# A fused convolution, attention and mixture-of-experts block on one core: key turning and key maximum moved ahead of the last scores, half of the norms moved to GpSimd

## The edit

In the list of jobs and in TensorE's program, the turning of the keys (KT0, KT1) goes ahead of the last two scores jobs (S2, S3), with the local output (O0) between them. VectorE takes the key maximum right after the last shift of q, and ScalarE raises the keys between its third and fourth pair of score exponentials. Four of the eight norms of each image are computed by GpSimd, ahead of `residual`, with semaphores of their own. The sum of two columns of `ksum` becomes a reduction of one operand.

```diff
--- before.py
+++ after.py
@@ -685,7 +685,7 @@
 
             ORDER = [(2, "PT0"), (1, "EKT0"), (1, "EKT1"), (0, "HT0"), (0, "HT1"), (1, "QST0"), (1, "QST1"), (2, "PT1"),
                      (0, "QK0"), (0, "QK1"), (1, "S0"), (1, "S1"), (1, "CTX"), (2, "PT2"), (2, "PT3"), (0, "QK2"), (0, "QK3"),
-                     (1, "S2"), (1, "S3"), (2, "O0"), (1, "V0"), (1, "MIX"), (0, "KT0"), (0, "KT1"), (2, "Y0"), (2, "Y1")]
+                     (0, "KT0"), (2, "O0"), (0, "KT1"), (1, "S2"), (1, "S3"), (1, "V0"), (1, "MIX"), (2, "Y0"), (2, "Y1")]
             JOBS = [[name for part, name in ORDER if part == which] for which in range(3)]
             PART = {name: part for part, name in ORDER}
 
@@ -693,7 +693,7 @@
             BY_DVE = [["QK0", "QK1", "QK2", "QK3"], ["S0", "S1", "CTX", "S2", "S3", "MIX"], ["Y0", "Y1"]]
             S = {name: sem("a_" + name) for name in
                  ("done0", "done1", "done2", "act_read0", "act_read1", "act_read2", "dve_read0", "dve_read1", "dve_read2", "bordered",
-                  "ht_ready", "kv_ready", "kmax_ready", "ek_ready", "u_ready", "q_exp", "q_inv", "qs_ready",
+                  "ht_ready0", "ht_ready1", "kv_ready", "kmax_ready", "ek_ready", "u_ready", "q_exp", "q_inv", "qs_ready",
                   "s_shift", "s_exp", "s_inv", "s_ready", "down_added", "chain")}
 
             def w(eng, name, count):
@@ -732,7 +732,7 @@
                     new, now, old = image(0), image(1), image(2)
 
                     def turn_h(name, c):
-                        w(pe, "ht_ready", 2 * new + c + 1)
+                        w(pe, f"ht_ready{c}", new + 1)
                         for j in range(CT):
                             ins = pe.transpose(bank(n, name)[:, j * P:(j + 1) * P], ht[new % 2][:, c * CT + j, :], ident)
                         return ins
@@ -850,13 +850,13 @@
                     job("PT3", turn_weights, 3)
                     job("QK2", q_and_k, 2)
                     job("QK3", q_and_k, 3)
+                    job("KT0", turn_keys, 0)
+                    job("O0", local)
+                    job("KT1", turn_keys, 1)
                     job("S2", scores, 2)
                     job("S3", scores, 3)
-                    job("O0", local)
                     job("V0", turn_values)
                     job("MIX", mix)
-                    job("KT0", turn_keys, 0)
-                    job("KT1", turn_keys, 1)
                     job("Y0", result, 0)
                     job("Y1", result, 1)
                 for n in range(-1, BATCH + 1):
@@ -976,23 +976,31 @@
                         q_exp(1)
                     if old is not None:
                         local_out()
-                    if now is not None:
-                        weights(2)
-                        weights(3)
                     if new is not None:
                         q_exp(2)
                         q_exp(3)
                     if now is not None:
-                        values_out()
+                        weights(2)
                     if new is not None:
                         keys_raised(0)
                         keys_raised(1)
+                    if now is not None:
+                        weights(3)
+                        values_out()
+                    if new is not None:
                         q0_out(0)
                         q0_out(1)
                 for n in range(-1, BATCH + 1):
                     step(n, at_step(n))
 
             def pool_program(pool, between):
+                def norm_second(i):
+                    if i >= 2:
+                        done(pool, "HT1", i - 2)
+                    for j in range(CT, BT):
+                        t = i * BT + j
+                        ins = pool.tensor_scalar(ht[i % 2][:, j, :], tok[:, t, :], sc_c[:, t:t + 1], sc_d[:, t:t + 1], ALU.mult, ALU.add)
+                    ins.then_inc(S["ht_ready1"], 1)
 
                 def step(n, image):
                     new, now, old = image(0), image(1), image(2)
@@ -1029,6 +1037,8 @@
                         own = tok[:, old * BT:(old + 1) * BT, :]
                         pool.tensor_tensor(own, own, res[:, old * BT:(old + 1) * BT, :], ALU.add).then_inc(added, 1)
 
+                    if n + 2 < BATCH:
+                        norm_second(n + 2)
                     if now is not None:
                         residual()
                     if old is not None and n < BATCH - 1:
@@ -1051,6 +1061,7 @@
                         if n >= BATCH - 1:
                             add_down()
                         add_result()
+                norm_second(0)
                 for n in range(-1, BATCH + 1):
                     step(n, at_step(n))
 
@@ -1077,13 +1088,13 @@
                     chain[0] += 1
                     dve.wait_ge(S["chain"], chain[0])
 
-                def norm(i, c):
+                def norm(i):
                     if i >= 2:
-                        done(dve, f"HT{c}", i - 2)
-                    for j in range(c * CT, (c + 1) * CT):
+                        done(dve, "HT0", i - 2)
+                    for j in range(CT):
                         t = i * BT + j
                         ins = dve.tensor_scalar(ht[i % 2][:, j, :], tok[:, t, :], sc_c[:, t:t + 1], sc_d[:, t:t + 1], ALU.mult, ALU.add)
-                    ins.then_inc(S["ht_ready"], 1)
+                    ins.then_inc(S["ht_ready0"], 1)
 
                 def step(n, image):
                     new, now, old = image(0), image(1), image(2)
@@ -1120,7 +1131,7 @@
 
                     def k_scale():
                         w(dve, "ek_ready", 2 * now + 2)
-                        link(dve.tensor_tensor(kinv[:, :], ksum[:, 0:1], ksum[:, 1:2], ALU.add))
+                        link(dve.tensor_reduce(kinv[:, :], ksum[:, :], AX.X, ALU.add))
                         link(dve.reciprocal(kinv[:, :], kinv[:, :]))
                         link(dve.scalar_tensor_tensor(kinv[:, :], kinv[:, :], linear_rows[:, 0:1], local_rows[:, :], ALU.mult, ALU.add))
 
@@ -1182,6 +1193,7 @@
                     if new is not None:
                         q_shift(2)
                         q_shift(3)
+                        k_max()
                     if now is not None:
                         scores_in(2)
                         scores_in(3)
@@ -1195,11 +1207,8 @@
                     if new is not None:
                         q_sum(2)
                         q_sum(3)
-                    if new is not None:
-                        k_max()
                     if n + 2 < BATCH:
-                        norm(n + 2, 0)
-                        norm(n + 2, 1)
+                        norm(n + 2)
                     if old is not None:
                         add(0)
                         stats(0)
@@ -1207,8 +1216,7 @@
                         if n == BATCH - 1:
                             scales_of_first()
                         stats(1)
-                norm(0, 0)
-                norm(0, 1)
+                norm(0)
                 for n in range(-1, BATCH + 1):
                     step(n, at_step(n))
```

## The computation

```python
h = layer_norm(x, norm1_g, norm1_b)
q = h @ Wq.T
kv = h @ Wkv.T                       # k = v = kv
# head 0: local attention, windows of 32 tokens and their two neighbours
# heads 1 to 7: linear attention
qs = softmax(q, axis=-1) * d ** (-0.5)
ks = softmax(k, axis=-2)             # over all tokens of the image
ctx = einsum('bhnd,bhne->bhde', ks, v)
out = einsum('bhnd,bhde->bhne', qs, ctx)
y = concat(local, out) @ Wproj.T + bproj
x = x + y
```

## Baseline

| what | value |
| --- | --- |
| median of 3 executions | 822.0 us (820.73 to 827.14) |
| profiled execution, its time and its span | 822.85 us, 821.0 us |
| granted TensorE clock, mean | 0.952 |
| busy PE, DVE, ACT, POOL over the span | 719.9, 588.2, 472.4, 429.3 us |
| 160 to 345 us (attention): PE, DVE, ACT, POOL busy | 151.0, 144.4, 125.4, 99.9 us of 185 |
| the same stretch: granted clock | 0.90 |

### Profiler output for the unedited kernel

One profiled execution on the slowest core, in us unless ns is written; L12 is line 12 of the kernel. 1 busy time (PEld: TensorE's weight loads), 2 busy tenths in 40 slices (PEclk: granted clock), 3 DMA queues, 4 the chain that ended last, 5 costly groups with the idle time before them and its releaser, 6 DMA issues.

```text
span 821.0 us, 19643 instructions
## 1 busy us (share of the span) xinstructions
PE 719.9 (88%) x5127; PEld 605.0 (74%) x5127; DVE 588.2 (72%) x1937; ACT 472.4 (58%) x1270; POOL 429.3 (52%) x486
## 2 busy tenths in 40 slices
PE   3899999377888888886999999999989999999992
PEld 1333343167877777775889898999989999999992
DVE  4698898756888888748677766646535656688885
ACT  4445542156777677655665545676665555566661
POOL 1111111025356666665377775777777764466663
PEclk9999999778999999989899989999999999999996
DMA  7211120110000000000211112432323422356664
GB/s 204 98 60 52 60 68 0 68 69 1 2 2 2 1 2 2 1 1 1 77 50 53 54 53 70 103 86 83 86 73 92 109 80 67 115 150 176 178 187 131
DMA packets 55940, 56.77 MB, mean 69 GB/s; under 512 B 10132, under 2 KB 47524, under 8 KB 55460
## 3 DMA queue, kind: packets, MB, share of 16 engines
q1 hardware_dynamic: 46272, 37.82, 16.7%
q0 software_dynamic: 8448, 17.45, 6.3%
q10 hardware_dynamic: 1124, 0.34, 0.2%
HBM read 32.89 MB, written 22.69 MB: 68 GB/s over the span
## 4 chain that ended last, share of the span: by engine, by line
PE 42%; DVE 8%; ACT 5%; issue 3%; DMA 1%; POOL 1%; SPq 0%; DVEq 0%; ACTq 0%; POOLq 0%
PE bank L1497 10%; PE bank L1469 5%; PE bank L1482 5%; PE bank L1471 5%; PE bank L1470 5%; PE bank L1807 4%; PE bank L1454 2%; PE bank L1763 2%; ACT hx L1929 1%; PE bank L1790 1%; PE bank L1753 1%; PE bank L1791 1%; PE bank L1792 1%; ACT raw L1929 1%; ACT mgv L1913 1%
## 5 line engine op out<-in xcount | busy, mean ns | idle before, releaser
L1400 POOL DMA_INDIRECT mixed<-yt,sidx x136 | 131.3, 965 | 86.8 <-ACT yt L1555 53.5
L1497 PE MATMUL bank<-w2T,hmt 128*128 (+1 forms) x816 | 113.9, 276 | 0.0
L556 DVE TENSOR_TENSOR res<-bank,norm 128x512 f32<-128x512 f32 x144 | 91.5, 683 | 18.1 <-PE bank L359 14.8
L1497 PEld LDWEIGHTS bank<-w2T,hmt 128*128 128x128 f32 (+1 forms) x816 | 102.2, 192 | 0.1
L1574 DVE TENSOR_TENSOR hm<-bank,sl 128x342 f32<-128x342 f32 x136 | 69.8, 513 | 37.5 <-ACT sl L1522 33.8
L1568 DVE TENSOR_TENSOR xl<-bank,xh 128x128 fp32r<-128x128 f32 x136 | 39.4, 289 | 65.5 <-ACT xh L1517 63.2
L452 POOL TENSOR_TENSOR redu<-redu_full,redu 32x512 fp32r<-32x512 f32 x16 | 20.5, 1281 | 110.2 <-ACT redu L424 110.2
L1251 POOL DMA_INDIRECT xs<-hx,didx x64 | 62.1, 970 | 24.8 <-issue 18.9
L1522 ACT ACTIVATE sl<-bank 128x342 f32<-128x342 f32 x136 | 62.1, 457 | 16.7 <-PE bank L1471 5.5
L359 PE MATMUL bank<-redu,w_taps 128*128 128x512 f32 x144 | 66.3, 508 | 4.5 <-DVE res L556 3.4
L1913 ACT ACTIVATE mgv<-bank,col 128x512 f32<-128x512 f32 x64 | 43.9, 686 | 45.4 <-PE bank L1792 44.8
(11 more groups left out here) (284 smaller groups left out, 1975.2 us busy)
## 6 DMA issues: line engine op xcount, KB each, us to landing
xg<-xs SPq DMA_DIRECT2D x136, 65.0 KB
res<-mixed SPq DMA_DIRECT2D x14, 512.0 KB, 4.3
xcm<-in_x_by_channel SPq DMA_DIRECT2D x8, 512.0 KB, 5.0
tok<-in_x SPq DMA_DIRECT2D x8, 512.0 KB, 4.2
out<-tok SPq DMA_DIRECT2D x14, 256.0 KB
mixed<-yt,sidx POOLq DMA_INDIRECT x136
w2T<-in_L_ffn_w SPq DMA_DIRECT2D x1, 1536.0 KB, 6.8
raw<-in_L_ffn_w SPq DMA_DIRECT2D x1, 1368.0 KB, 6.3
```

The source lines that it names most:

```text
L556: dve.tensor_tensor(prod[t].rearrange("p (h w) -> p h w", w=SIDE), tapb[g % TB][:, :].rearrange("p (h w) -> p h w", w=SIDE), norm[s][:, 16 ...
L1400: pool.indirect_dma_start(mixed, bass.IndirectOffsetOnAxis(sidx[n % RY][:, :], 0), yt[n % RY][:, :], None).then_inc(scattered[n % RS], 16)
L1497: ins = pe.matmul(y_bank(n)[:, 0:P], hmt[n % 2][0:m, k, :], w2T[0:m, c], start=(k == 0), stop=(k == len(HT) - 1))
```

## A guess before measuring

The prediction took ScalarE's late bank release (L920) and TensorE's work behind it to bound each image: 20.6 us, 0.3 below before, seven times 2 us. With perhaps 1 us at the start, about 3 us in all: 819.5 us, range 814 to 826.

## Timing with the edit

The kernel now needs 0.57% more time.

The changed kernel takes 828.0 us (median of 8 executions, 824.8 to 829.6) against 822.1 us before. The ratio is 1.0057, with a 95% interval of 1.0033 to 1.0082: it is slower by a little over half a per cent. The profiled execution took 824.81 us, with a span of 823.0 us, at a mean granted clock of 0.947; it is one of the two quickest of the eight.

What follows compares the result with a forecast made beforehand.

Steps and rivals of the forecast that it cites:

- The bank dependency: Attention stage: Y1 and the next EKT0 take KT0's and KT1's banks, released only by L920; this gives back most of the gain.
- The period of 20.6 us: Attention stage, per image: 13.3 us from first mask to L920's release, then TensorE 0.9 and 6.4; 0.3 us below before.
- The baseline: Attention stage of the kernel before: an image costs 20.9 us, read from L1098 beginning at 230.28 and again at 251.16.
- The strongest rival named: Norms start beside GpSimd's scaling of qs; 0.8 us delay reaches second addition, PT1, scores: 21.3 us an image, 825 us; no separate chance.
- The sum of the two key sums: kinv's sum, 1.63 us, need not wait for GpSimd as a one-input reduction, but product L1125 inherits the wait: nothing counted.
- The start of the stage: At the attention stage's start the key maximum no longer stands behind the sums: perhaps 1 us gained.
- The condition for more than 1%: A gain over 1% (chance 0.17) needs the image period below 20 us, which needs L920 off the path.

## Review

### Why the prediction was wrong

**Main cause.** The forecast was 819.5 us, range 814 to 826, and the kernel takes 828.0. In its new order TensorE reaches the second result job while the bank that this job is to fill is held by turned keys, which ScalarE copies out last in a step. TensorE stands still for 2.77 us, and behind that wait it is granted its lower clock: in one period 0.50 of full speed for the 5.9 us that follow the wait, in the next 0.51 for 2.9 us, and 0.85 or 0.92 as the mean over an image's whole period. With the old assignment of banks put back and nothing else, the kernel takes 818.6 us, 9.4 less; with the wait filled by repeated matmuls and the banks left as changed, 815.9 us, 12.2 less, although the bank comes free no earlier. At full clock an image's period is 20.5 us both with the bank released that late and with the old assignment, so the late release itself costs nothing. The lower clock behind the wait is therefore more than the whole slowdown of 6 us, and the bank assignment is what put the wait there.

**The bank dependency: right, its price wrong.** The prediction said that the second result job and the next turning of the raised keys take over the banks of the turned keys, and that this gives back most of the gain. The trace shows that wait in six periods, and the new bank assignment put alone into the kernel before costs 2.5% (841.5 us). But the prediction priced it by the time to the release and TensorE's work behind it at full clock, and by these alone it costs nothing: at full clock the period is 20.5 us with the late release and without it. It costs through the clock.

**The period of 20.6 us: right only at full clock.** The prediction summed a period from two parts: 13.3 us from the step's first mask (VectorE's first addition of the mask to scores) to the release of the bank, then 7.3 us of TensorE's work, 0.9 for the second result job and 6.4 from there to the next first mask. The first part held: 13.0 us in the trace (248.09 to 261.10). The step that failed is the second, the term for TensorE's work behind the wait. These were durations read in a period in which TensorE had 2.4 GHz. With the wait filled, the clock is 1.00, the period 20.5 us and this part about 7.5; as changed, the same stretch from the job's start to the next mask is 10.05 us in a period at 0.85 (238.04 to 248.09) and 8.77 at 0.92 (261.10 to 269.87), against 7.3 forecast. The periods come out at 21.7 to 23.1 us. The rows then show matmuls at both levels: eight transposes of the normed tokens take 1.04 us at 2.4 GHz and 1.84 behind the wait, most of them at 1.2.

The Trainium skill, "TensorE: Matmul & The Clock Gate", section "What's actually happening", has it that the throttled state is the default and that activity releases it. The runs agree: 2.8 us of added matmuls in each period brought the clock from 0.85 and 0.92 to 1.00.

**The baseline: one period taken for all.** The prediction called 20.9 us the price of an image before. That is one of two periods at full clock; the five full periods from 214.77 to 322.13 us average 21.5 us, because three of them were at 0.92. In one of these the granted clock was 0.50 for 1.96 us behind TensorE's wait for the raised keys and 0.67 for 2.0 us more; in the next, at full clock, it was 1.00 all the way behind the same wait. So the kernel before already lost time in the same way (the same filling takes about 5 us off it, ratio 0.9939), and the change moved it from a mixture of full and 0.92 to one of 0.92 and 0.85. Over five full periods the mean went from 21.5 to 22.2 us. Against an average at an unknown clock, a forecast of 0.3 us a period could not tell the sign. (The forecast's own sum, 3 us off 822.0, gives 819.0 and not 819.5; that changes nothing here.)

**The strongest rival named: wrong for this kernel.** The prediction's way to a slower kernel was that VectorE's norms, now beside GpSimd's work, would be late and delay the second addition. The norms are slower there (four take 1.69 us, half of eight took 1.07), but with all norms back on VectorE the kernel takes 825.3 us, the same ratio to before (1.0055 against 1.0057). VectorE waits 1.9 to 3.3 us for TensorE in each of the five full periods, so it has that time to spare. The time forecast for that way, 825 us, was near by luck. The route itself exists, though: once the clock is full, with the wait filled or the old banks put back, it is these norms and the second addition that TensorE waits for last, and the period is 20.5 us, not the 21.3 of the forecast.

**The sum of the two key sums: right.** The prediction counted nothing for its new form, since the product behind it would inherit the wait for GpSimd. The sum, now a one-operand reduction, takes 0.14 us instead of 1.63, and the product behind it takes over the wait: it starts at 243.54, lasts 1.26 us and ends at 244.80, with GpSimd's addition (242.42 and 2.37 us). The Trainium skill, "GPSIMD Engine Reference", in the property table of section "1. Specifications", says that GpSimd shares its SBUF interfaces with VectorE, with contention for VectorE instructions of two SBUF inputs; the trace agrees in both kernels (before, the sum of two inputs, from 246.54 for 1.63 us, ended with GpSimd's addition at 248.16). It costs nothing here, since VectorE waits for scores afterwards.

**The start of the stage: right.** "Perhaps 1 us" was gained: the first mix is scaled at 191.99 us instead of 192.97.

**The condition for more than 1%: not refuted, and not enough.** A gain of over 1% was said to need a period below 20 us, and for it ScalarE's last copy of the turned keys off the path. With the old bank assignment put back it was off, and the period still took 20.5 us: TensorE then waited 2.15 us for VectorE's norm, and for the second addition behind it.

**What stays open.** In the traces the change takes 4.1 us more over the seven periods and, after its gain at the start and about 1 us later in the kernel, 2 us in all; the medians differ by 6. The other executions of the changed kernel show a mean granted clock of 0.939 to 0.946, all below the 0.947 of the profiled one, which fits more periods at the lower level, but they have no trace. Why a 2.77 us wait is followed by more slow matmuls than the 2.97 us wait in the kernel before was not isolated either; the wait and what stood around it moved together. No run has all norms on VectorE at full clock, so what their move to GpSimd is worth there is open.

### What to carry to other kernels

Where jobs take buffers in rotation, moving a job moves what its successors wait for: look for the job one rotation later and for who releases the buffer last. A sum over TensorE's work behind a wait needs the clock of those rows, so read the granted clock of several periods before one of them is called typical. Where matmuls behind a wait are slow, filling the wait with harmless repeated matmuls is a cheap test of what the clock costs, and may itself be faster.

### What the runs showed of the hardware

More work made the kernel faster: 24 more matmul instructions in each period (181 against 157) took 12.2 us off the changed kernel and about 5 off the kernel before (ratio 0.9939), with the granted clock at 1.00 in the full periods of both. With the wait open, periods of one and the same program alternate between two lengths (21.8 and 22.8 to 23.1 us) as the granted clock alternates between 0.92 and 0.85; with it filled, they repeat to 0.02 us. The length of the wait alone does not tell what follows it: behind 2.77 us the clock fell in every full period, behind 2.97 us in the kernel before in three of five, and behind 2.15 us with the old banks put back in one of five.
